# Inverse row transform inside the main loop's end, and forward row transform and mixing in six banks each

**Trace summary.** One profiled execution on the slowest core, in us unless ns is written; L12 is line 12 of the kernel. 1 busy time (PEld: TensorE's weight loads), 2 busy tenths in 40 slices (PEclk: granted clock), 3 DMA queues, 4 the chain that ended last, 5 costly groups with the idle time before them and its releaser, 6 DMA issues. The chain is left out here.

```text
span 5170.7 us, 101350 instructions
## 1 busy us (share of the span) xinstructions
PE 4003.1 (77%) x39344; PEld 3068.6 (59%) x39344; DVE 2241.4 (43%) x4535; ACT 2084.0 (40%) x3050; POOL 1057.9 (20%) x700
## 2 busy tenths in 40 slices
PE   0278888896788888967888889778888896867258
PEld 0167777742677777526777775267777751763146
DVE  6543433431434334315334334153343331687666
ACT  1243443355434433555334335553343355221112
POOL 0122321321213212203122123031231230000120
PEclk9989999998899999888999999889999988878679
DMA  9402102200021012000120120001201201000000
GB/s 214 135 20 75 57 20 66 66 1 15 19 73 59 20 57 75 1 15 20 59 73 20 57 65 11 14 21 56 75 20 57 74 1 30 2 1 0 0 1 9
DMA packets 168686, 213.28 MB, mean 41 GB/s; under 512 B 156402, under 2 KB 158679, under 8 KB 159874
## 3 DMA queue, kind: packets, MB, share of 16 engines
q1 hardware_dynamic: 166514, 182.84, 12.1%
q10 hardware_dynamic: 1680, 23.60, 1.8%
HBM read 147.28 MB, written 59.12 MB: 40 GB/s over the span
## 5 line engine op out<-in xcount | busy, mean ns | idle before, releaser
L725 POOL TENSOR_TENSOR rstd<-var,mhalf 128x16 f32<-128x16 f32 x320 | 931.2, 2910 | 44.1 <-POOL var L722 4.4
L722 POOL TENSOR_TENSOR var<-ssum,eps 128x16 f32<-128x16 f32 x320 | 69.4, 217 | 3179.7 <-DVE ssum L678 3179.7
L678 DVE TENSOR_REDUCE ssum<-sq 128x16 f32<-128x512 f32 x640 | 437.6, 684 | 502.5 <-ACT sq L696 493.1
L708 ACT ACTIVATE h<-tp,gb 128x512 f32<-128x512 f32 x640 | 550.5, 866 | 144.4 <-PE tp L442 141.6
L442 PE MATMUL tp<-ident,xn 128*128 128x128 f32 x2560 | 434.3, 299 | 182.6 <-DVE xn L669 113.0
L442 PEld LDWEIGHTS tp<-ident,xn 128*128 128x128 f32 x2560 | 326.7, 154 | 294.0 <-DVE xn L669 207.4
L481 PE MATMUL aux<-fwd_w,pix 128*128 128x96 f32 x4096 | 469.7, 277 | 23.2 <-ACT pix L714 16.2
L434 PEld LDWEIGHTS main<-convw,h 128*128 128x128 f32 x3072 | 391.9, 202 | 154.8 <-issue 154.8
L481 PEld LDWEIGHTS aux<-fwd_w,pix 128*128 128x128 f32 x4096 | 464.7, 194 | 30.5 <-ACT pix L714 21.9
L696 ACT ACTIVATE sq<-main 128x512 f32<-128x512 f32 x480 | 288.2, 600 | 474.7 <-PE main L434 425.0
L569 DVE COPY t_w<-aux 128x384 f32<-128x384 f32 (+1 forms) x224 | 105.7, 472 | 792.5 <-PE aux L481 491.2
(11 more groups left out here) (223 smaller groups left out, 5547.3 us busy)
## 6 DMA issues: line engine op xcount, KB each, us to landing
mixw<-mix_scratch SPq DMA_DIRECT2D x16, 4608.0 KB, 18.7
y_scratch<-t_w SPq DMA_DIRECT2D x256, 144.0 KB
yd<-y_scratch SPq DMA_DIRECT2D x32, 1152.0 KB, 7.3
mix_scratch<-mixw SPq DMA_DIRECT2D x64, 288.0 KB, 4.7
mixw<-mix_scratch ACTq DMA_DIRECT2D x1, 4608.0 KB, 13.7
h<-in_L_tok_w1r ACTq DMA_DIRECT2D x6, 576.0 KB, 10.4
h<-in_L_tok_w1i ACTq DMA_DIRECT2D x6, 576.0 KB, 10.3
h<-in_L_tok_w2r ACTq DMA_DIRECT2D x6, 576.0 KB, 18.3
```

The lines of the kernel that those rows point to most:

```text
L678: dve.tensor_reduce(ssum[:, c % 4, :], sq[:, c % 2, :].rearrange("p (n c) -> p n c", c=CH), AX.X, ALU.add).then_inc(red_done, 1)
L708: act.activation(out, in_, fn, bias=gb[:, 1, stage:stage + 1] if l is None else gb[:, 1, bass.ds(stage, 1)], scale=gb[:, 0, stage:stage + ...
L725: pool.tensor_tensor(rstd[:, c % 4, :], var[:, c % 4, :], mhalf[:, :], ALU.pow).then_inc(rstd_done, 2)
```

**Starting point.**

| | before |
|---|---|
| time, median of 3 runs | 5176.1 us (5170.6 to 5191.34) |
| profiled execution: time / span | 5172.52 us / 5170.7 us |
| mean granted TensorE clock | 0.904 |
| busy share of TensorE, VectorE, ScalarE, GpSimd | 77%, 43%, 40%, 20% |
| inverse matmuls (L408) | 387.7 us busy, x8192 |
| column transform matmuls (L481) | 469.7 us busy, x4096 |
| mixing matmuls (L510) | 322.9 us busy, x9216 |
| row transform copies on VectorE (L569 into xs) | 164.4 us busy, x256, 642 ns each |

**Task.**

```python
def spectral_conv(x, w1, w2):
    b, c, h, w = x.shape
    x_ft = jnp.fft.rfft2(x)
    out_ft = jnp.zeros((b, w1.shape[1], h, w // 2 + 1), dtype=x_ft.dtype)
    out_ft = out_ft.at[:, :, :M1, :M2].set(jnp.einsum('bixy,ioxy->boxy', x_ft[:, :, :M1, :M2], w1))
    out_ft = out_ft.at[:, :, -M1:, :M2].set(jnp.einsum('bixy,ioxy->boxy', x_ft[:, :, -M1:, :M2], w2))
    return jnp.fft.irfft2(out_ft, s=(h, w))
...
for i in range(LAYERS):                       # LAYERS, M1, M2 = 4, 12, 12
    x1 = spectral_conv(h, w1, w2)
    x2 = jnp.einsum('bchw,oc->bohw', h, conv_w[i]) + conv_b[i][None, :, None, None]
    h = layer_norm(x1 + x2)                   # over the channels, and gelu but for the last
```

**Change tried.** The inverse row transform of the next unit is issued inside the main loop of the present one: steps 0 to 3 behind the iterations 15 to 18, two steps behind each of 19 and 20; its banks are still aux0 and aux1, with semaphores of their own. Its copies stand in the instruction streams of VectorE and ScalarE among those of the loop's end. In the forward part, the column transform goes to main0 and main1. The row transform is cut by groups of four column frequencies (y) and by image half (b), in six steps, each into a bank of its own; the copies out are 12 for each engine, of 32x192, for 8 of 32x288, and `xs` is laid out by y. The mixing has six banks of its own as well, and waits, for group y, only for the copies of group y. The main loop waits at chunks 0, 2 and 4 for the mixing's banks.

```diff
-AX_EMBED, AX_ROWS, AX_A, AX_B, AX_MIX, AX_C = 1, 4, 4, 2, 3, 4
+AX_EMBED, AX_ROWS, AX_A, AX_B, AX_MIX, AX_C = 1, 4, 4, 3, 3, 4
...
-        XC = KX * KQ * 2 * MODE
-        xs = sb("xs", [128, XC + MODE])
+        XC = 2 * KX * MODE
+        xs = sb("xs", [128, KQ * (XC + MODE)])
...
-        xv = xs[:, 0:XC].rearrange("p (x n b k a) -> p x n b k a", x=KX, n=2 * KQ, b=NB, k=4)
+        xv = xs[:, :].rearrange("p (y n) -> p y n", y=KQ)[:, :, 0:XC].rearrange("p y (s x b k a) -> p y s x b k a", s=2, x=KX, b=NB, k=4)
...
+
+        def inv_banks(c):
+            return {NCH - 1: (0,), NCH: (1,), NCH + 1: (2,), NCH + 2: (3,), NCH + 3: (4, 5), NCH + 4: (6, 7)}.get(c, ())
...
+        def mix_bank(k):
+            return (main[0], main[1], main[2], main[3], tp[0], tp[1])[k]
+
+        def row_bank(y, b):
+            return ((main[2], main[3]), tp, aux)[y][b]
...
+        def pe_inverse(pe, g, u, stage, m, k):
+
+            j, a, e = k % 2, k // 2, k % 2
+            n = inv_of(g, u, stage)
+            if k == 0:
+                pe.wait_ge(yd_in[u], g * (LAYERS * 16) + stage * 16 + 16)
+                pe.wait_ge(main_free, m + 12)
+            pe.wait_ge(inv_free[j], n + k // 2)
+            for i in range(8):
+                for half in range(2):
+                    mm = pe.matmul(aux[j][64 * half:64 * half + 48, 64 * i:64 * i + 64], ydv[:, u, 8 * e + i, :, :, a].rearrange("p s n -> p (s n)"),
+                                   inv_r[:, 64 * half:64 * half + 64], start=True, stop=True, skip_group_check=True)
+            mm.then_inc(inv_full[j], 1)
...
+        AUX_AT = {0: 2, 2: 1, 4: 0}
+
+        def pe_main(pe, g, s, u, l, nxt):
+
...
+            if s > 0:
+                for j in range(2):
+                    pe.wait_ge(inv_free[j], inv_of(g, u, layer) + AX_C)
             for c in range(NCH + LAG + (1 if turns else 0)):
                 if c < NCH:
                     bank = wide[c % 6]
+                    if s > 0 and c in AUX_AT:
+                        for j in range(2):
+                            pe.wait_ge(aux_free[j], n - AUX_AT[c])
...
-
-        def pe_forward(pe, g, s, u, l):
+                if nxt is not None:
+                    for k in inv_banks(c):
+                        pe_inverse(pe, g, *nxt, m, k)
+
+        def pe_forward(pe, g, s, u, l, nxt):
             m, n = base_of(g, s, u, l)
+            if nxt is not None:
+                for j in range(2):
+                    pe.wait_ge(inv_free[j], inv_of(g, *nxt) + AX_C)
             if s == 0:
...
-                n = n + AX_C
...
-                    mm = pe.matmul(aux[j][:, 48 * i:48 * i + 96],
+                    mm = pe.matmul(main[j][:, 48 * i:48 * i + 96],
                                    pv[:, c0 + i, 2 * ap:2 * ap + 2, :].rearrange("p a r -> p (a r)"),
                                    fwd_w[:, :], start=True, stop=True, skip_group_check=True)
                 mm.then_inc(aux_full[j], 1)
+            done = n
             n = n + AX_A
-            for j in range(2):
-                pe.wait_ge(aux_free[j], n)
+            for y in range(KQ):
+                for b in range(NB):
+                    rows = row_bank(y, b)[:, 0:192].rearrange("p (s a n) -> p s a n", s=2, a=2)
+                    for ap in range(2):
+                        if y == 0 and b == 0:
+                            for j in range(2):
+                                pe.wait_ge(aux_free[j], done + AX_A // 2 * (ap + 1))
+                        for part, table in enumerate((fwd_re, fwd_im)):
+                            mm = pe.matmul(rows[:, :, ap, :], tv[:, ap, b, part, 4 * y:4 * y + 4].rearrange("p k c -> p (k c)"),
+                                           table[:, :], start=(part == 0), stop=(part == 1), skip_group_check=True)
+                    mm.then_inc(aux_full[b], 1)
 
             if u == 0:
                 pe.wait_ge(mixw_in, (g * LAYERS + (0 if s == 0 else (l + 1)) + 1) * 16)
-            for k in range(2 * AX_B):
-                j, ap, b = k % 2, k // 2, k % 2
-                pe_aux(pe, j, n + k // 2)
-                for y in range(KQ):
-                    for part, table in enumerate((fwd_re, fwd_im)):
-                        mm = pe.matmul(aux[j][:, 96 * y:96 * y + 96], tv[:, ap, b, part, 4 * y:4 * y + 4].rearrange("p k c -> p (k c)"),
-                                       table[:, :], start=(part == 0), stop=(part == 1), skip_group_check=True)
-                mm.then_inc(aux_full[j], 1)
-            n = n + AX_B
-            for j in range(2):
-                pe.wait_ge(aux_free[j], n)
             for k in range(2 * AX_MIX):
                 j, y, x0 = k % 2, k // 2, M1 // 2 * (k % 2)
-                pe_aux(pe, j, n + k // 2)
+                bank = mix_bank(k)
+                if j == 0:
+                    for b in range(NB):
+                        pe.wait_ge(aux_free[b], n + y + 1)
                 for x in range(M1 // 2):
...
+                            at = y * (XC + MODE) + (part * KX + half * M1 + x0 + x) * MODE
                             flat = k == 0 and x == 0 and half == 0
-                            mm = pe.matmul(aux[j][64 * half:64 * half + 64, MODE * x:MODE * x + 2 * MODE],
+                            mm = pe.matmul(bank[64 * half:64 * half + 64, MODE * x:MODE * x + 2 * MODE],
...
-        def drain_inverse(eng, j, g, s, u, l):
-            _, n = base_of(g, s, u, l)
-            for k in range(j, 2 * AX_C, 2):
-                a, e = k // 2, k % 2
-                eng.wait_ge(aux_full[j], n + (k // 2 + 1))
-                copy(eng, j, zv[0:112, :, a, :, e, :],
-                     aux[j][0:112, :].rearrange("p (i d r) -> p r d i", i=8, d=2)).then_inc(aux_free[j], 1)
+        def drain_inverse(eng, j, g, u, stage, k):
+            n = inv_of(g, u, stage)
+            a, e = k // 2, k % 2
+            eng.wait_ge(inv_full[j], n + (k // 2 + 1))
+            copy(eng, j, zv[0:112, :, a, :, e, :],
+                 aux[j][0:112, :].rearrange("p (i d r) -> p r d i", i=8, d=2)).then_inc(inv_free[j], 1)
...
-            else:
...
-                copy(eng, j, out, aux[j][:, 0:384].rearrange("p (c n) -> p n c", c=8)).then_inc(aux_free[j], 1)
+                copy(eng, j, out, main[j][:, 0:384].rearrange("p (c n) -> p n c", c=8)).then_inc(aux_free[j], 1)
             n = n + AX_A
-            for k in range(j, 2 * AX_B, 2):
-                ap, b = k // 2, k % 2
-                eng.wait_ge(aux_full[j], n + (k // 2 + 1))
+            for y in range(KQ):
+                eng.wait_ge(aux_full[j], n + y + 1)
                 for ky in range(4):
                     rows = slice(32 * ky, 32 * ky + 32)
-                    out = xv[rows, :, :, b, ky, 2 * ap:2 * ap + 2].rearrange("p x n a -> p n a x")
-                    ins = copy(eng, j, out, aux[j][rows, 0:288].rearrange("p (n a x) -> p n a x", n=2 * KQ, a=2))
+                    ins = copy(eng, j, xv[rows, y, :, :, j, ky, :].rearrange("p s x a -> p s a x"),
+                               row_bank(y, j)[rows, 0:192].rearrange("p (s a x) -> p s a x", s=2, a=NA))
...
-                     aux[j][:, 0:192].rearrange("p (m z) -> p m z", z=4 * NA)).then_inc(aux_free[j], 1)
+                     mix_bank(k)[:, 0:192].rearrange("p (m z) -> p m z", z=4 * NA)).then_inc(aux_free[j], 1)
...
             for d in range(NCH - 3, NCH):
                 scale(d)
-
-        def act_main(act, g, s, u, l):
+                if nxt is not None:
+                    drain_inverse(dve, 0, g, *nxt, 2 * (d - NCH + 3))
+            if nxt is not None:
+                drain_inverse(dve, 0, g, *nxt, 6)
...
+                if nxt is not None:
+                    for k in inv_banks(c - 1):
+                        if k % 2:
+                            drain_inverse(act, 1, g, *nxt, k)
+            if nxt is not None and not turns:
+                drain_inverse(act, 1, g, *nxt, 7)
 
...
@@ -821,19 +856,17 @@
                 def embed(g):
                     for u in range(UNITS):
                         drain_embed(eng, j, g, u)
-                        main_of(eng, g, 0, u, None)
+                        main_of(eng, g, 0, u, None, (0, 0) if u == 1 else None)
                         drain_forward(eng, j, g, 0, u, None)
 
                 def layer(g, l):
                     for u in range(UNITS):
-                        drain_inverse(eng, j, g, 1, u, l)
-                        main_of(eng, g, 1, u, l)
+                        main_of(eng, g, 1, u, l, (1, l) if u == 0 else (0, l + 1))
                         drain_forward(eng, j, g, 1, u, l)
 
                 def last(g):
                     for u in range(UNITS):
-                        drain_inverse(eng, j, g, LAYERS, u, None)
-                        main_of(eng, g, LAYERS, u, None)
+                        main_of(eng, g, LAYERS, u, None, (1, LAYERS - 1) if u == 0 else None)
 
                 def mlp(g):
```

(63 more changed lines are left out.)

**Effect.** Faster: a run takes 5.0% less time than it did.

| | before | after |
|---|---|---|
| time, median of 4 runs | 5173.35 us (5163.33 to 5191.34) | 4914.98 us (4904.44 to 4920.59) |
| profiled span | 5170.7 us | 4918.8 us |
| mean granted TensorE clock | 0.904 | 0.907 |
| TensorE busy | 4003.1 us (77%) | 4018.7 us (82%) |

The ratio is 0.9495, 95% interval 0.9462 to 0.9527: 258 us less. TensorE is busy about as long as before; what went is its idle time, 1168 us of the span before and 900 after.

A forecast was written before the change was run, and what follows sets the result against it. TensorE was taken to bound this part, its idle time being what can be won: 115 us (inverse) and 130 us (forward) make 245, giving 4931. Adding 15 us for the clock gave 4946 us, range 4870 to 5050.

The forecast's parts named there:

- Forward: Row transform of the forward part: TensorE's waits for banks and copies go, saving 4.1 us each, 130 us in all.
- Inverse: End of the main loop: inverse steps fill TensorE's gaps behind ScalarE's activation, saving 3.6 us each, 115 us in all.
- what stays idle: Deduction per inverse of about 1.5 us, for the last turn and ScalarE's late copies of steps 3, 5 and 7.
- Clock: Denser work may more often meet the low granted clock, 0.68 in one dense inverse: 15 us lost.
- The way to a slower kernel: Touched stages' granted clock falls from about 0.95 to 0.88, costing 240 us, copy waits 32: 5205 us; slower chance 0.03.

The follow-up runs named there:

- the forward half: Kernel before with only the forward part changed (own banks, groups by y), inverse ahead of the main loop as before: 4957.63 us, ratio 0.9581.
- the inverse half alone: Kernel before with only the inverse row transform laid over the main loop's end, forward part as before: 5090.02 us, ratio 0.9844.

**Why the prediction was right, and where it was off.**

The prediction was 4946 us; 4915 was measured, inside the range of 4870 to 5050. Its mechanism holds: TensorE bounds the Fourier layers, the change takes away no work (TensorE busy 4003 us before, 4019 after), and its idle time between parts went (1168 us of the span before, 900 after). The main cause of the 258 us is the forward half: with it alone the kernel took 4958 us, 213 less; with the inverse half alone 5090, 80 less, and on top of the forward half the inverse half brought 43. Two terms were mis-sized, in opposite ways, and the third had the wrong sign, so that the total came out near the measured time in part by luck: the errors cancel.

- **Forward, said to save 4.1 us in each of 32 parts, 130 us.** The row transform went from 9.9 to 5.9 us, 127 us in all; that step was right, and so was the reason, that the copies of the next groups hide behind the mixing of this one. With the mixing made to wait for the copies of all groups, the kernel took 5021 us, 106 more. Two things were missed. The idle 2.7 us ahead of the mixing had also cost the mixing its clock: 10.1 us for 8.7, 44 us in all. And TensorE had stood another 0.8 us on the mean behind the column transform, until both of its banks were copied out; the wait for half of them ended that, and the stretch from the first column matmul to the first row matmul went from 15.5 us to 14.6, some 30 us in all, at the same granted clock of 0.99. These 127, 44 and 30 us, less some 12 by which the rest of the layer stages got longer, are the 188 us between the two profiled executions. By the medians the term came out at 213 us.
- **Inverse, said to save 3.6 us in each of 32, 115 us.** The stretch it stands in did that: 23.7 us before (11.2 of the loop's end and 12.5 of the inverse), 19.8 after. Of it the inverse half alone left 80 us, because TensorE then waits 1.45 us for ScalarE's last inverse copy ahead of the column transform, where it had waited 0.67, and runs the column transform behind it at a lower granted clock: 17.1 us for 15.5, 24 times, 37 us. The prediction had allowed 1.5 us for what stays idle, and that was its size, but not for the clock behind it. That wait was not needed so early: moved to the first matmul that reuses the banks, the kernel took 4859 us, 56 less than the changed one. Not counted either was that the main loop, up to the start of its last chunk, takes 34.8 us with the inverse half alone and 35.6 in the changed kernel, for 33.3 before.
- **Clock, said to cost 15 us because denser work may lower it.** It went the other way. The mean granted clock is 0.907 after and 0.904 before, and with the last wait moved, which leaves TensorE the least idle time, 0.913. Up to the last mixing the trace's clock records hold 584 us of the lower level before, 529 after and 447 with the wait moved; with the forward half alone it was 505, with the inverse half alone 577. The granted clock of 0.68 in one inverse, which the fear rested on, was that of a stretch behind the loop's back edge, where TensorE had stood 4.3 us; after the change the first main loop matmuls stand there, and the clock is 0.68 again.

The way to a slower kernel that the prediction named, the gaps having kept the clock up, is not borne out: the mean granted clock was 0.904 before, 0.907 to 0.913 with gaps closed in the forward part, 0.905 with those of the loop's end alone, and lowest, 0.903, where a gap was put back ahead of the mixing. (Its terms, 4931, 240 and 32, make 5203 and not the 5205 that it gave.)

The page "TensorE: Matmul & The Clock Gate" of the Trainium skill says in its section "A second HAM failure mode: psum-queue depth-cycling" that short idle times between groups of matmuls, in a kernel that cycles through PSUM banks, can make the clock swing between its levels. The traces agree: 2.5 us of idle time ahead of the mixing, added alone, took it from 8.7 to 10.0 us. By that rule closing such gaps wins more than their idle time, and with the forward half alone it did: TensorE stood 137 us less, and the span was 188 us shorter. With both halves it did not: 268 us less idle time, and 252 of the span.

What stays open: the lower level takes 7.0 us of the main loop with its inverse in each layer stage on the mean after the change, 6.4 with the forward half alone, and 5.4 before. No run shows why; moving the wait for the inverse's copies left it at 7.0. Nor does each wait bring a low stretch: with the same 1.45 us ahead of the column transform 22 of 24 had one in the changed kernel, and 18 of 24 with the inverse half alone. Why the two halves together fall 35 us short of their sum, 17 in the profiled executions, is not shown either.

**What to carry to other kernels.**

Where TensorE bounds a stage, an idle gap can cost more than its length: look at the granted clock of the part behind it, and at the same matmuls elsewhere at full clock. But look at the clock before you blame it: a part that got shorter may only have lost a wait at its end. When parts of a pipeline are laid over one another, look at each wait that closed the old part: put it in front of the first instruction that really reuses the bank, here worth 56 us for one moved wait. Give each step of a short chain its own bank, and order the steps so that the consumer needs only the first group's copies to start.

**What the runs showed of the hardware.**

- Short idle times of TensorE can have a price behind them. 1.45 us ahead of the column transform: the 128 matmuls of that part take 16.0 us or more in 22 of 24 stages; 0.67 us, with the same dense work ahead: 14.4 us in all 24 (with the less dense work of the kernel before ahead of it, 3 of 24 had a low stretch all the same). 2.5 us ahead of the mixing: 10.0 us on the mean, with a low stretch in 26 of 32; none: 8.7 us in all 32. The clock records know only two levels, half and full (1.2 and 2.4 GHz).
- A low stretch costs about 1.6 us here, so a part with one in it takes 11 to 16% longer, while the slices of the page, in tenths, read 9 nearly all along before and after.
- Copies on 32 partitions: 32x288 took 0.65 us and 32x192 0.50 us on VectorE, where one on 128 partitions of 192, between other layouts, took 0.36. Cutting the copies finer, 12 for 8 on each engine, made them longer in sum (6.0 for 5.2 us) and the kernel faster, since they were no longer waited for.
